# First products operand by operand, another order in rounds 0 and 1, and a last cell summed from transposed parts

## The edit

At the start, half of P is cleared ahead of the filler products and the rest behind; the first context block is split in two parts, one low part on GpSimd; the first key and query products (`first_k`, `first_q`) wait for each operand just ahead of the matmul that reads it. In rounds 0 and 1 jobs of the table stand elsewhere, the gates' low parts and small bias and gain operations too. At the end, the last cell is no longer formed row by row: its kept and entered parts are transposed apart, and VectorE adds the two. The choice of x on GpSimd comes before the power for the keys. The keys are scaled behind the statistics of `Xo`. Two latent products change places. x with its bias enters the last output product by a product with the identity, and two filler products stand ahead of the router in place of three.

```diff
+        kept_half = inverse_t[:, 0:KD * S]
...
-                first = [[("k", 1, 3)], [("xt", 2), ("v", 2, 0), ("wo", 0)], [("q", 2, 0)], [("v", 2, 1)]]
-                second = [[], [("k", 2, 0), ("k", 2, 1)], [("xc", 0)], [("gfi", 0), ("ot", 1)]]
+                first = [[("k", 1, 3)], [("xt", 2), ("v", 2, 0), ("k", 2, 0), ("wo", 0)], [("v", 2, 2)], [("v", 2, 1)]]
+                second = [[], [("k", 2, 1), ("q", 2, 0)], [("xc", 0)], [("gfi", 0), ("ot", 1)]]
             elif b == NB - 1:
-                first = [[], [("kv", 0), ("wo", b - 1)], [("kv", 1)], [("gfi", b - 1), ("ot", b)]]
-                second = [[("k", b, 2), ("k", b, 3)], [("gc", b - 2), ("v", b, 2)], [("xc", b - 1)], []]
+                first = [[], [("kv", 0), ("wo", b - 1)], [], [("gfi", b - 1), ("ot", b)]]
+                second = [[("k", b, 2), ("k", b, 3)], [("gc", b - 2), ("v", b, 2), ("kv", 1)], [("xc", b - 1)], []]
             else:
                 even = b % 2 == 0
-                first = [[], [("q", b, 1) if even else ("xt", n), ("v", b, 2), ("wo", b - 1)], [("k", n, 0), ("k", n, 1)], [("v", n, 1)]]
+                first = [[], [("q", b, 1) if even else ("xt", n)] + [("v", b, 2)] * (b > 2) + [("wo", b - 1)], [("k", n, 0), ("k", n, 1)], [("v", n, 1)]]
                 second = [[("k", b, 2), ("k", b, 3)], [("gc", b - 2), ("v", n, 0)], [("xc", b - 1)] if even else [("q", n, 0), ("xc", b - 1)],
                           [("gfi", b - 1), ("ot", b)]]
-                if b == 5:
-                    second[0].append(("ct", 0))
-                    first[1].insert(0, ("ct", 1))
-                    first[2].append(("ct", 2))
+                if b > 3:
+                    second[1].append(("ct", b - 4))
             return (second if place else first)[c]
 
         BEFORE0 = [("xt", 0), ("k", 0, 0), ("q0", 0, 0)]
-        FIRST0 = [("q0", 0, 1), ("k", 0, 1)]
-        AFTER0 = [("gc", NB - 2), ("wo", NB - 1), ("kv", 2)] + [(n, NB - 1) for n in ("cl", "x1", "gfi", "gc", "xo")]
+        FIRST0 = [("k", 0, 1), ("q0", 0, 1)]
+        AFTER0 = [("gc", NB - 2), ("wo", NB - 1), ("cl", NB - 1), ("kv", 2)] + [(n, NB - 1) for n in ("x1", "gfi", "gc", "xo")]
 
         def left_by(key):
             if key[0] == "v":
@@ -305,15 +304,16 @@
                 return "dve"
             return "act" if key[0] in ("ot", "gfi", "gc", "kv", "xo") else "both"
 
-        J1 = Jobs([bank[i] for i in (4, 5, 0, 7, 6)], [bank[1], bank[6], bank[0]], [bank[i] for i in (2, 6, 3, 1, 2, 4, 5, 3)],
-                  [(key, left_by(key)) for key in BEFORE0 + FIRST0 + [k for p in range(HEADS0 // 2) for i in range(2) for k in around0(p, i)] + AFTER0], {"xc": bank[7]})
+        J1 = Jobs([bank[i] for i in (4, 5, 0, 7, 6)], [bank[1], bank[6], bank[0]], [bank[i] for i in (2, 6, 1, 3, 2, 4, 5, 3)],
+                  [(key, left_by(key)) for key in BEFORE0 + FIRST0 + [k for p in range(HEADS0 // 2) for i in range(2) for k in around0(p, i)] + AFTER0], {"xc": bank[7], "ct": bank[7]})
+        KEPT = bank[1]
...
-        PB1 = [bank[4], bank[5], bank[6], bank[2]]
+        PB1 = [bank[4], bank[5], bank[2], bank[3]]
         ZT, YT = [bank[5], bank[7]], [bank[1], bank[3]]
         KB1 = [bank[0][:, 0:D], bank[0][:, D:2 * D], bank[1][:, 0:D]]
-        OB1, WB1, IB1 = [bank[3], bank[0]], bank[1], bank[7]
+        OB1, WB1, IB1 = [bank[0], bank[1]], bank[6], bank[7]
...
+            def gates_low(k):
+
+                pool.wait_ge(wg_high, k + 3)
+                pool.tensor_tensor(Wg[1][:, k, :], Wg_raw[:, k, :], Wg[0][:, k, :].bitcast(F), ALU.subtract).then_inc(wg_split, 1)
+
             power0(0)
             power0(1)
-
-            pool.wait_ge(whi, 6)
+            pool.wait_ge(whi, 2)
+            pool.tensor_tensor(cTs[1][:, 0, 1, :], cT[:, 0, 1, :], cTs[0][:, 0, 1, :].bitcast(F), ALU.subtract).then_inc(ct_split, 1)
+
+            pool.wait_ge(whi, 7)
             pool.tensor_tensor(W0H[CR:128, 1, 1, :], chunks(raw_v, KD)[CR:128, 1, :], W0H[CR:128, 1, 1, :].bitcast(F), ALU.subtract).then_inc(wv_split, 1)
-            pool.wait_ge(whi, 8)
+            pool.wait_ge(whi, 9)
...
+                if b == 1:
+                    gates_low(0)
                 if b:
                     power1(b - 1)
+                if b == 1:
+                    gates_low(1)
...
             choose_t(NB - 1)
+            choose_x(NB - 1)
             pool.wait_ge(kss, 1)
             power(rk[:, :], ssk[:, :], LT * H1).then_inc(rkd, 1)
-            choose_x(NB - 1)
...
+            def first_k(dst, cols, cH, cL):
+
+                pe.wait_ge(whi, 3)
+                pe.matmul(dst, W0H[:, 0, 0, cols], cH[:, 0, :], start=True, stop=False)
+                pe.wait_ge(ct_first, 1)
+                pe.matmul(dst, W0H[:, 0, 0, cols], cL[:, 0, :], start=False, stop=False)
+                pe.wait_ge(k_split, 1)
+                pe.matmul(dst, Wkv0L[:, 0, cols], cH[:, 0, :], start=False, stop=False)
+                pe.matmul(dst, W0H[:, 0, 1, cols], cH[:, 1, :], start=False, stop=False)
+                pe.wait_ge(ct_split, 1)
+                return pe.matmul(dst, W0H[:, 0, 1, cols], cL[:, 1, :], start=False, stop=True)
+
+            def first_q(dst, cols):
+
+                pe.wait_ge(whi, 4)
+                emptied(("xt", 0))
+                for k in range(KD):
+                    for v in range(2):
+                        pe.matmul(dst, Wq0[0][:, k, cols], xnT0[v][:, k, :], start=k == v == 0, stop=False)
+                pe.wait_ge(q_split, 1)
+                for k in range(KD):
+                    m = pe.matmul(dst, Wq0[1][:, k, cols], xnT0[0][:, k, :], start=False, stop=k == KD - 1)
                 return m
...
+                if key == ("xo", NB - 1):
+                    pe.wait_ge(kept_set, 1)
+                    pe.wait_ge(normed, NB + 1)
+                    turn_rows(KEPT, kept, KD).then_inc(kept_t, 1)
...
-            for k in range(KD):
-                pe.matmul(hx, xo_cT[:, k, :], WFO[:, k, :], start=k == 0, stop=False)
+            pe.matmul(hx, xo_cT[:, 0, :], WFO[:, 0, :], start=True, stop=False)
+            pe.wait_ge(entered_set, 1)
+            turn_rows(bank[7], entered, KD).then_inc(entered_t, 1)
+            pe.matmul(hx, xo_cT[:, 1, :], WFO[:, 1, :], start=False, stop=False)
...
-            turn_rows(bank[7], cell2, KD).then_inc(cell_t, 1)
...
+            turn_keys(2)
...
+            of_latents(bank[7], 0).then_inc(qkd, 1)
             for i in range(KD):
                 for k in range(KD):
                     m = pe.matmul(bank[6][:, i * S:(i + 1) * S], Wlat[:, k, i * 128:(i + 1) * 128], zT[:, k, :], start=k == 0, stop=k == KD - 1)
             m.then_inc(qtd, 1)
-            of_latents(bank[7], 0).then_inc(qkd, 1)
...
+            pe.wait_ge(biased, 1)
+            pe.wait_ge(qt_a, 1)
+            pe.matmul(WB1[0:S, 0:D], ident[0:S, 0:S], Xo[:, :], start=True, stop=False)
...
-                return pe.matmul(WB1[0:S, 0:D], o1T[:, c, :], Wo1[:, c, :], start=c == 0, stop=c == 1)
+                return pe.matmul(WB1[0:S, 0:D], o1T[:, c, :], Wo1[:, c, :], start=False, stop=c == 1)
...
-            keep_warm(3, bank[6])
+            keep_warm(2, bank[2])
...
-            high(cTs[0][:, 0, :, :], cT[:, 0, :, :])
+            for k in range(2):
+                high(cTs[0][:, 0, k, :], cT[:, 0, k, :])
...
+                if p == 2:
+                    act.wait_ge(ld_small, 16 * 4)
+                    act.activation(gains[:, :], rowb[:, 0:4], ACT.Tanh).then_inc(tanh_g, 1)
+                if p == 5:
+                    gates_high(0)
+                    gates_high(1)
                 if c % 2 and p + 1 < HEADS0 // 2:
...
-            dve.memset(P[:, :, :], 0.0).then_inc(zeroed, 1)
+            dve.memset(P[:, 0:2, :], 0.0).then_inc(zeroed, 1)
+            dve.memset(P[:, 2:QUAD, :], 0.0)
...
-            low_part(cTs[1][:, 0, :, :], cT[:, 0, :, :], cTs[0][:, 0, :, :], 1, ct_split)
-            low_k(tile_of(raw_k, 0), 0, 2)
+            low_part(cTs[1][:, 0, 0, :], cT[:, 0, 0, :], cTs[0][:, 0, 0, :], 1, ct_first)
+            low_k(tile_of(raw_k, 0), 0, 3)
             beside(BEFORE0[0])
-            low_tile_q(0, 3)
+            low_tile_q(0, 4)
             for key in BEFORE0[1:]:
                 beside(key)
-            low_k(tile_of(raw_k, 1), 128, 4)
-            low_tile_q(1, 5)
+            low_k(tile_of(raw_k, 1), 128, 5)
+            low_tile_q(1, 6)
...
+                if p == 4:
+                    dve.wait_ge(ld_small, 16 * 4)
+                    dve.tensor_scalar(cell2[:, :], cell2[:, :], 2.0, None, ALU.mult).then_inc(celld, 1)
+                    out_low(0)
+                if p == 8:
+                    dve.tensor_scalar(qk_gain[:, :], colv[:, QN_G:QN_G + 1], colv[:, KN_G:KN_G + 1], DH ** -0.5, ALU.mult, ALU.mult)
+                    dve.tensor_scalar(bob[:, 1, :], bob[:, 1, :], gains[0:S, 1:2], None, ALU.mult)
+                if c == 0 and b in (3, 5):
+                    beside(("k", b, 2))
...
+                    if key == ("wo", 0):
```

(90 more changed lines are left out.)

23 lines of the change are left out of this document (4 added, 19 removed).

## The program it belongs to

```
x = x + tanh(g_xattn[0]) * attention0(layernorm(x), ctx_768)      # 8 heads of 64, no mask
x = x + tanh(g_ffn[0])   * lstm_like(layernorm(x))                # below
x = x + tanh(g_xattn[1]) * attention1(ctx_768, layernorm(x), mask)  # keys: context and latents, 4 heads
x = x + tanh(g_ffn[1])   * experts(layernorm(x))                  # 32 experts, top 4, and 4 shared parts

def attention0(x, context):              # x (8, 100, 256), context (8, 361, 192)
    q, k, v = x @ Wq, context @ Wk, context @ Wv      # inner size 512, split in 8 heads
    return softmax(q k^T / 8) v @ Wo + bo

def lstm_like(x):                        # scans the 8 batches as steps; rows are the 100 positions
    def step(c, xt):
        ft = sigmoid(xt @ wf.T + c @ uf.T + bf)
        it = sigmoid(xt @ wi.T + c @ ui.T + bi)
        gt = tanh(xt @ wc.T + c @ uc.T + bc)
        return ft * c + it * gt
    return tanh(x @ wo.T + c_final @ uo.T + bo)

def attention1(context, latents, mask):  # layernorm of both, q from latents, k and v from both
    q, k = rmsnorm(q) / 8, rmsnorm(k)    # per head of 64
    return softmax(masked(q k^T)) v @ Wo.T + bo

def experts(x):
    w = normalised top 4 of softmax(x @ router_w.T + bias)
    h = silu(x @ gate_w) * (x @ up_w)    # 32 experts of 128, plus a shared part of 512
    return sum over experts of w * (h @ down_w), plus the shared part
```

## Where the time went without the edit

| | |
|---|---|
| median of 3 runs | 270.21 us (269.98 to 270.46) |
| profiled execution, its own time | 270.18 us |
| its span on the slowest core | 268.3 us |
| granted TensorE clock | 1.0 on the cores (one 0.999) |
| TensorE busy | 254.5 us (95%) |
| VectorE busy | 188.2 us (70%) |
| ScalarE busy | 142.8 us (53%) |
| GpSimd busy | 66.8 us (25%) |
| chain that ended last | TensorE 81%, VectorE 9%, ScalarE 4%, issue 3%, GpSimd 2% |

### Its profile

The page is one execution under the profiler, slowest core; times in us unless marked ns, Lnnn a source line. Parts: engine busy times, 40 slices in busy tenths (PEclk is TensorE's granted clock), DMA queues, the critical chain, the costliest instruction groups (busy, mean ns, idle before and its releaser), DMA issues.

```text
span 268.3 us, 5156 instructions; the slowest of 8 cores (267.5 to 268.3 us)
## 1 busy us (share of the span) xinstructions
PE 254.5 (95%) x1902; PEld 204.1 (76%) x1902; DVE 188.2 (70%) x447; ACT 142.8 (53%) x351; POOL 66.8 (25%) x77
## 2 busy tenths in 40 slices
PE   5899998899999999999999999999987999999995
PEld 2468896689978988888787988887865557777774
DVE  5498888657977874985876596484876857867540
ACT  2285765953755674376175656554544616574720
POOL 2046562701600520250071032042392100000000
PEclk9999999999999999999999999999999999999999
DMA  6999990010001002000000000019830394683200
GB/s 147 293 255 353 318 300 33 0 58 2 0 3 56 1 2 55 4 0 2 0 2 1 1 2 2 0 24 310 248 125 2 89 318 144 181 289 86 73 0 15
DMA packets 6480, 25.46 MB, mean 95 GB/s; under 512 B 1096, under 2 KB 2008, under 8 KB 5176
## 3 DMA queue, kind: packets, MB, share of 16 engines
q1 hardware_dynamic: 6456, 25.14, 30.6%
HBM read 25.04 MB, written 0.10 MB: 94 GB/s over the span
## 4 chain that ended last, share of the span: by engine, by line
PE 81%; DVE 9%; ACT 4%; issue 3%; POOL 2%; DVEq 0%; POOLq 0%; ACTq 0%
PE bank L550 14%; PE bank L552 12%; PE bank L551 12%; PE bank L573 7%; PE bank L594 6%; PE bank L929 6%; PE bank L561 5%; PE bank L739 3%; PE bank L600 2%; PE bank L685 2%; PE bank L684 2%; PE bank L672 1%; PE bank L673 1%; POOL rk L410 1%; PE bank L920 1%
## 5 line engine op out<-in xcount | busy, mean ns | idle before, releaser
L994 ACT ACTIVATE P<-bank,nmax 100x361 f32<-100x361 f32 x64 | 35.4, 565 | 31.9 <-DVE nmax L1256 31.8
L410 POOL TENSOR_TENSOR RS<-MV,nhalf 100x1 f32<-100x1 f32 x18 | 10.1, 560 | 117.3 <-DVE MV L1210 74.7
L1256 DVE TENSOR_REDUCE nmax<-bank 100x1 f32<-100x361 f32 x64 | 29.7, 525 | 3.3 <-PE bank L594 3.2
L1262 DVE COPY PT<-bank 128x300 f32<-128x300 f32 x32 | 14.8, 462 | 18.3 <-PE bank L561 18.2
L1368 DVE TENSOR_TENSOR wL<-w_raw,wH 128x1024 fp32r<-128x1024 f32 x18 | 21.8, 1238 | 7.7 <-ACT wH L970 7.7
L561 PE MATMUL bank<-ident,P 100*128 100x100 f32 x192 | 22.0, 249 | 0.1
L561 PEld LDWEIGHTS bank<-ident,P 100*128 100x128 f32 x192 | 19.2, 140 | 1.8 <-ACT P L994 0.3
L1221 DVE TENSOR_TENSOR kT0L<-bank,kT0H 128x362 fp32r<-128x362 f32 x32 | 16.2, 530 | 6.0 <-ACT kT0H L970 5.8
L970 ACT ACTIVATE wH<-w_raw 128x1024 fp32r<-128x1024 f32 x18 | 18.5, 1060 | 0.0
L550 PE MATMUL bank<-WgH,xcH 128*100 128x256 f32 (+1 forms) x52 | 18.4, 353 | 0.0
L573 PE MATMUL bank<-PT,v 128*64 128x100 f32 (+1 forms) x384 | 18.4, 251 | 0.0
(11 more groups left out here) (270 smaller groups left out, 701.3 us busy)
## 6 DMA issues: line engine op xcount, KB each, us to landing
w_raw<-in_wmoe SPq DMA_DIRECT2D x5, 1536.0 KB, 8.0
w_raw<-in_wmoe SPq DMA_DIRECT2D x4, 1024.0 KB, 9.2
cT<-in_ctx_t SPq DMA_DIRECT2D x8, 362.0 KB, 6.5
w_raw<-in_wmoe SPq DMA_DIRECT2D x4, 512.0 KB, 4.5
Wg_raw<-in_wgate SPq DMA_DIRECT2D x1, 1536.0 KB, 13.8
w_raw<-in_w SPq DMA_DIRECT2D x4, 256.0 KB, 6.3
Wlat<-in_wlat SPq DMA_DIRECT2D x1, 768.0 KB, 9.5
X<-in_x SPq DMA_DIRECT2D x1, 672.0 KB, 10.8
```

Of the source, the lines that this page charges most:

```text
L994: act.activation(P[:, g % QUAD, 0:L], SBANK[g % QUAD][0:S, 0:L], ACT.Exp, bias=nmax[:, g:g + 1], accum_out=esum[:, g:g + 1]).then_inc(expd, 1)
L1256: dve.tensor_reduce(nmax[:, g:g + 1], SBANK[g % QUAD][0:S, 0:L], AX.X, ALU.max, negate=True).then_inc(maxed, 1)
```

## A guess before measuring

TensorE was taken as the bound, busy 254.5 of 268.3 us, so only its idle or filler time could be won. Terms 1.0 + 0.8 + 0.8 + 0.45 = 3.05 us of 270.2 gave 267.2 us, range 265.4 to 268.9.

## On the chip

The kernel now needs 1.1% less time.

The changed kernel takes 267.37 us (median of 5 runs, 267.23 to 268.72) against 270.21 us for the kernel before: a ratio of 0.9892, 95% interval 0.9864 to 0.9921. It is 2.84 us faster, inside the predicted range and 0.17 us from the predicted 267.2 us.

What follows compares the result with a forecast made beforehand.

Steps and rivals of the forecast that it cites:

- The start: Before the first transposes: clearing half of P starts fillers about 0.9 us earlier, operand-wise waits hide a little more; 1.0 us.
- Rounds 0 and 1: From 42 to 56 us: earlier gate-weight splits, also on GpSimd, and moved bias work win half of TensorE's 1.6 us idle; 0.8 us.
- The end of the cell: Up to the latents' product: earlier choice of x and shorter cell path, less 0.4 us for key scalings; 0.8 us.
- Ahead of the router: At the router: x enters through TensorE, sparing a vector addition, and two fillers replace three; 0.45 us.
- The feared loss: Rounds 0 to 2: high parts ahead of ScalarE's exponentials and reordered cells stall TensorE; 271.0 us, chance of slower 0.06.

## Looking back

### Why the prediction came out right, and where its terms were off

The forecast was 267.2 us, from 1.0 us at the start, 0.8 us in rounds 0 and 1, 0.8 us in the end of the cell and 0.45 us ahead of the router. Measured: 267.37 us, 2.84 us less than 270.21 us. The total was met in part by luck: one step failed, and gains that the forecast did not name made up for it.

The main cause is that TensorE stands waiting less, in several places, while its products stayed: it is busy for 254.5 us of a span of 268.3 us before and for 254.8 us of 265.4 us after. The largest single place is one that the forecast did not name. From the values of round 3 to those of round 6 core 0 gained 1.43 us, and most of it comes from the three transposes of the context rows, small jobs of 0.22 us a pair. Moved from round 5 into rounds 4, 5 and 6, into a bank of their own, and with nothing else changed, they shortened this part by 0.98 us (the kernel took 269.54 against 270.49 us). Put back into round 5 of the changed kernel they lengthened it by 1.19 us (268.61 against 267.37 us). With the transposes spread but left in the common ring of banks it was 0.46 us longer (268.01 us), so of the 1.19 us 0.46 us is the bank's and the rest the place's.

**The start, forecast 1.0 us.** Half of P is cleared ahead of the fillers, so that they and the first transposes begin earlier. Right in sum, not in its parts. On core 0 the first transposes came 0.48 us earlier, on the mean of the eight cores 0.62 us (10.06 to 9.44 us), not 0.9 us, although the fillers began 1.07 us earlier (3.05 to 1.98 us). The weight loads of the fillers on core 0 after the change show why:

```profile
7.22 0.29 PEld L778 LDWEIGHTS bank<-P 100*100 100x100 f32 x1 [0.56 <-issue]
8.07 0.29 PEld L778 LDWEIGHTS bank<-P 100*100 100x100 f32 x1 [0.56 <-issue]
8.72 0.17 PEld L778 LDWEIGHTS bank<-P 100*100 100x100 f32 x1 [0.36 <-issue]
9.15 0.14 PEld L681 LDWEIGHTS bank<-ident,XN 100*128 100x128 f32 x1 [0.26 <-issue]
```

They stand 0.85 us apart and only at the end 0.43 us, on core 0 from about 8.3 us before the change and 8.7 us after it. The granted clock reads 1.00 throughout here, but a spacing twice as long is what the lower of the two levels would give. One more of the fillers ran at the slow spacing, and that took back part of the earlier start. The Trainium skill's page "TensorE: Matmul & The Clock Gate", part 1, says that the window by which the clock is set runs free of the kernel's start; that fits the step, which came on different cores between 6.2 and 8.8 us after the change.

The forecast also took x as standardised before 7.4 us. That holds on core 1, which it had read (7.33 us), and on two others; on the other five cores of the kernel before it was ready only at 8.8 to 9.6 us. After the change three cores waited for it, by 0.61, 0.21 and 0.20 us. From the first transposes to the first value product six cores gained 0.50 to 0.55 us (core 0: 22.73 to 22.20 us) and the other two 0.17 and 0.02 us, where the forecast had counted 0.1 us. Waiting for operands one by one is the likely cause; it was not tried alone.

The change has a second collision here. It put the low part of one context half on GpSimd, and beside it VectorE's last standardisation of x took 1.03 us in place of 0.41 us on core 3, the slowest of the profiled run:

```profile
9.13 0.95 POOL L480 TENSOR_TENSOR cTL<-cT,cTH 128x362 fp32r<-128x362 f32 x1
9.20 1.03 DVE L1268 TENSOR_SCALAR XN<-X,MV,RS 100x256 f32<-100x256 f32 x1 [0.25 <-POOL RS L412]
...
10.37 0.53 PE L681 MATMUL bank<-ident,XN 100*128 100x100 f32 x4 [0.61 <-DVE XN L1268]
```

The lengthening is as long as TensorE's wait. On cores 4 and 6, the two that gained little, a weight subtraction took 1.03 and 1.00 us in place of 0.28 us beside the same GpSimd operation, and TensorE then waited 0.73 us. No run took this operation off GpSimd again.

**Rounds 0 and 1, forecast 0.8 us.** This step failed. The forecast held that splits of the gate weights done earlier and on GpSimd would take out half of TensorE's idle time. From the first value product to the third, the kernel lost 0.52 us instead (42.10 to 42.62 us). The addition of the bias to x on VectorE, 0.41 us before, took 2.07 us beside a subtraction on GpSimd of 1.84 us that the change had moved ahead of the choice of x, to where the addition stands. With the addition two steps earlier it took 0.43 us and the stretch was 1.17 us shorter (22.02 to 20.85 us). So the new order itself gains 0.65 us over these rounds, and this one collision took back more than that. The step had priced GpSimd's help at nothing for VectorE. With GpSimd's two subtractions moved later, the collision struck another VectorE operation, a subtraction of gate weights, 5.87 us in place of 0.95 us, and the kernel took 274.56 us. The Trainium skill's page "GPSIMD Engine Reference", section "Specifications", says that GpSimd's way to SBUF is shared with VectorE and that instructions of VectorE with two SBUF inputs contend there; the trace agrees: the copies and subtractions that read PSUM kept their 0.46 and 0.53 us.

**The end of the cell, forecast 0.8 us.** Right in size (19.63 to 18.89 us, 0.74 us), and right in most of its parts: counted from the values of round 7, the tanh ended 0.53 us earlier (forecast 0.6 us), the update of x began 1.10 us earlier, and the key scalings took 0.38 us back (forecast 0.4 us). It was wrong in what the earlier choice of x is worth. The forecast held that the choice ended last, at 201.04 us, and had to go first. With the choice behind the power for the keys again and the rest kept, the stretch was 19.07 us: only 0.18 us belong to the order on GpSimd. The other 0.56 us came with the rest, the last cell summed from transposed parts and the keys scaled elsewhere; how they share it was not tried. Before, the choice ran beside the scaling of the keys and a low part on VectorE and took 1.17 + 1.79 us; with only the low part beside it it took 2.06 us.

**Ahead of the router, forecast 0.45 us.** Right in mechanism, mis-sized. The vector chain does end last: the transposes waited 0.42 us for it with two fillers. From the output product to the transposes the time fell from 3.61 to 3.28 us, 0.33 us: the addition is gone, but the standardisation that now reads PSUM takes 0.55 us in place of 0.41 us. The part from the latents to the output product grew by 0.13 us, with the product that adds x in it, which leaves 0.20 us. That the third filler itself was worth anything was not tried alone.

**The feared loss, 271.0 us.** The forecast's way to the other side was that ScalarE's two high parts of gate weights, ahead of the exponentials, make TensorE wait in rounds 0 to 2. The loss came where it was feared, but small and from another engine: moving the bias addition on VectorE alone won it back, with the high parts where they were.

The sum was right by luck: the unseen gain of 1.4 us in rounds 4 to 6, and of 0.4 us in rounds 3 and 7, stood against 1.3 us that rounds 0 to 2 failed to bring and 0.3 us at the end.

### What to carry to other kernels

Compare two traces by the stretches between the same pieces of work on the same core: here these agreed to 0.05 us where whole runs differed by a microsecond, and they showed a gain that no busy total could. Small jobs that pass through a shared ring of buffers cost what they make their neighbours wait: here three transpose pairs of 0.22 us each cost 1.19 us more in one round and in the ring than spread and in a bank of their own. Before work is put on GpSimd, look at which VectorE operations that read SBUF will run beside it: moving one small VectorE operation out of the way won 1.17 us of stretch.

### What the runs showed of the hardware that was not expected

- With GpSimd's two low parts moved later, a VectorE subtraction of two SBUF operands, 0.95 us alone, took 5.87 us beside four GpSimd operations that followed each other: it was not let in between them and ended 0.81 us after the last. In the kernel before, the same kind of subtraction took its 0.95 us inside a GpSimd operation, and that one took 2.92 us in place of 1.83 us. So either engine can be the one that is held.
- An operation with one SBUF tensor operand is slowed too: VectorE's standardisation of x took 1.03 us in place of 0.41 us beside a GpSimd subtraction of 0.95 us.
- In the same run two idle times of TensorE, 3.62 and 1.59 us with 0.7 us of work between them, were followed by a granted clock of 0.50 (1.2 GHz) from 60 to 64 us, while TensorE was fully busy again: beside their own length they cost 0.9 to 2.4 us in the next stretch, by the core.
- An earlier start makes the kernel more open to late loads and to a lower clock. Before, on seven of eight cores of the profiled run the fillers ended well behind the standardisation of x, and only on core 4 nearly with it (first transposes at 9.7 to 10.5 us). After, three cores waited for x, by 0.6 us and twice 0.2 us, the 0.6 us by the collision with GpSimd told above. With the choice of x on GpSimd moved back and nothing else, one core of the profiled run waited 1.8 and 0.6 us, its clock then fell to 0.50 from 14 to 16 us, and its first value product came at 34.3 us. In the profiled runs the first value product began between 32.4 and 33.2 us before and between 30.6 and 32.6 us after: earlier, but spread more.
